# Gated cross-attention with an 8-expert layer: preparing the next expert's tokens earlier, and splitting weights on other engines

**Profile.** The page is one execution under the profiler, slowest core; times in us unless marked ns, Lnnn a source line. Parts: engine busy times, 40 slices in busy tenths (PEclk is TensorE's granted clock), DMA queues, the critical chain, the costliest instruction groups (busy, mean ns, idle before and its releaser), DMA issues. The chain is left out here.

```text
span 3074.1 us, 47892 instructions
## 1 busy us (share of the span) xinstructions
PE 2908.6 (95%) x14607; PEld 2441.6 (79%) x14607; DVE 2066.7 (67%) x3913; ACT 1370.9 (45%) x3801; POOL 1337.2 (43%) x1269
## 2 busy tenths in 40 slices
PE   8899999999999999999937989999998999999898
PEld 7788888888888888888836878778787877878786
DVE  6567667777667777667645585866768576676754
ACT  5455555555555555555503333434334343433432
POOL 1433333333333333333334566464556646455652
PEclk9999999999999999999968999999999999999999
DMA  7211121112201122101121333243233324323322
GB/s 252 70 56 55 36 63 57 41 54 67 71 21 52 54 63 67 55 17 38 42 90 42 103 123 104 86 132 96 96 102 118 108 86 133 98 93 102 110 82 74
DMA packets 166050, 246.59 MB, mean 80 GB/s; under 512 B 37289, under 2 KB 82577, under 8 KB 165959
## 3 DMA queue, kind: packets, MB, share of 16 engines
q1 hardware_dynamic: 148551, 197.09, 20.4%
q0 software_dynamic: 17408, 48.48, 4.8%
HBM read 186.69 MB, written 60.75 MB: 80 GB/s over the span
## 5 line engine op out<-in xcount | busy, mean ns | idle before, releaser
L32 PE MATMUL psum<-wh,hT 128*128 128x512 f32 x3072 | 732.3, 396 | 13.8 <-DVE wh L1653 13.3
L1175 POOL TENSOR_TENSOR probs<-exp_scores,inv_sums 128x512 f32<-128x512 f32 (+1 forms) x512 | 349.1, 703 | 818.4 <-PE psum L630 462.0
L32 PEld LDWEIGHTS psum<-wh,hT 128*128 128x128 f32 x3072 | 584.9, 191 | 141.9 <-DVE wh L1653 10.7
L32 PE MATMUL psum<-xb,wa 128*128 128x512 f32 x2688 | 628.7, 392 | 41.4 <-POOL xb L1780 23.8
L32 PEld LDWEIGHTS psum<-xb,wa 128*128 128x128 f32 x2688 | 506.7, 189 | 153.3 <-issue 28.3
L824 ACT ACTIVATE exp_scores<-psum,neg_max 128x154 f32<-128x154 f32 x1024 | 383.3, 391 | 77.6 <-DVE neg_max L931 75.3
L32 PE MATMUL psum<-wo,attnT 128*128 128x512 f32 x1536 | 412.7, 404 | 1.4 <-DVE attnT L913 1.4
L32 PE MATMUL psum<-xT,wq 128*128 128x512 f32 x1536 | 383.3, 398 | 5.7 <-PEq L97 4.2
L32 PEld LDWEIGHTS psum<-xT,wq 128*128 128x128 f32 x1536 | 288.4, 189 | 74.6 <-issue 4.4
L32 PEld LDWEIGHTS psum<-wo,attnT 128*128 128x128 f32 x1536 | 270.6, 189 | 46.6 <-DVE attnT L913 1.8
L1773 POOL TENSOR_TENSOR wh<-w_raw,wh 128x512 fp32r<-128x512 f32 x128 | 176.2, 1392 | 244.6 <-DVE wh L1648 244.6
(11 more groups left out here) (176 smaller groups left out, 4215.4 us busy)
## 6 DMA issues: line engine op xcount, KB each, us to landing
w_raw<-in_L_ffn_w_dram SPq DMA_DIRECT2D x256, 256.0 KB, 2.7
w_raw<-in_L_ffn_w_dram SPq DMA_DIRECT2D x64, 512.0 KB, 4.1
x_in<-in_x_dram SPq DMA_DIRECT2D x16, 1024.0 KB, 5.1
partial<-in_x_dram SPq DMA_DIRECT2D x64, 256.0 KB, 2.7
x_dram<-x SPq DMA_DIRECT2D x16, 1024.0 KB, 5.1
out_dram<-x SPq DMA_DIRECT2D x16, 1024.0 KB, 7.1
values_dram<-stage SPq DMA_DIRECT2D x8, 640.0 KB, 4.6
keys_dram<-stage SPq DMA_DIRECT2D x4, 1232.0 KB, 8.0
```

The lines of the kernel that those rows point to most:

```text
L32: ins = pe.matmul(out, stationary(s), moving(m), start=first and n == 0, stop=last and n == len(PASSES) - 1, skip_group_check=added)
L1175: ins = pool.tensor_tensor(probs[:, cols].rearrange("p (h n) -> p h n", n=wide)[:, :, 0:n], exp_scores[:, u % 2, :, first:first + n], inv_ ...
```

**Old kernel.**

| | before |
|---|---|
| median of 3 runs | 3073.31 us (3071.28 to 3076.69) |
| profiled execution | 3075.78 us, span 3074.1 us |
| TensorE matmul (PE) busy | 2908.6 us, 95% |
| VectorE (DVE) busy | 2066.7 us, 67% |
| ScalarE (ACT) busy | 1370.9 us, 45% |
| GpSimd (POOL) busy | 1337.2 us, 43% |
| first work of the expert part (load of the slots) | 1588.40 us |
| first transposes of tokens | 1608.49 us |
| first up product | 1636.01 us |

**Reference program.**

```python
x = x + tanh(g_xattn) * xattn(layernorm(x), ctx, Wq, Wk, Wv, Wo, bo)   # x: (4, 2048, 512), 16 heads of 64, 154 context rows
x = x + tanh(g_ffn) * ffn(layernorm(x), router_w, w1, w2)

def ffn(x, router_w, w1, w2):            # E = 8 experts, D = 512, F = 2048, T = 8192 tokens, C = T / E = 1024
    probs = softmax(x_flat @ router_w)
    expert_idx = argmax(probs); gate = probs[expert_idx]
    pos = cumsum(onehot(expert_idx)) - 1 # place of the token in its expert
    keep = pos < C
    expert_in[expert_idx, pos] += x_flat * keep
    hidden = gelu(einsum('ecd,edf->ecf', expert_in, w1))
    expert_out = einsum('ecf,efd->ecd', hidden, w2)
    return expert_out[expert_idx, pos] * (gate * keep)
```

**Change tried.**

- The gathered tokens of the next expert have four buffers in place of two. All four are gathered, and their statistics and normalisation done, in the pairs of the first half.
- The high parts of w1 and of all chunks of w2 are made by ScalarE (before: VectorE made those of w1, and those of w2 in the first half).
- The low parts of w2 in the second half are made by VectorE and GpSimd in turn (before: all by VectorE); in the first half by GpSimd, as before.
- The sums of blocks of w1 and of x share one buffer in place of one each. w1 of pair 0 of the next expert is prepared in pair 6 of the first half, of pair 1 after down chunk 6 of the second half, of pair 2 at its end.
- The transposes come after down chunks 1, 4, 8 and 10 of the second half (before: 0, 3, 7, 10).
- At the entry, for expert 0, the transposes use all eight banks, and the sums of each tile are put in a place of their own in `kept`; two pairs of w1 are prepared ahead of the tokens.

```diff
-    xg = sb(stack, "xg", [P, 2, 2, D], F32)
+    xg = sb(stack, "xg", [P, TILES, 2, D], F32)
...
-    TRANSPOSES = (0, 3, 7, 10)
+    TRANSPOSES = (1, 4, 8, 10)
+    NEXT_W1 = 6
+    SCATTERS = (1, 2, 3, 5)
+    GATHERS = (9, 11, 12, 13)
...
+    def low_by_dve(j):
+        return j % 2 == 0 and not 2 <= j < FC + 2
...
-    def transposed_bank(t, half):
-        return 4 + 2 * (t % 2) + half
+    def transposed_bank(e, t, half):
+        return 2 * t + half if first(e) else 4 + 2 * (t % 2) + half
...
     @block.scalar
...
+        def w1_hi(e, p):
+            n = PAIRS * e + p
+            r = p % 2
+            act.wait_ge(raw1_loaded[r], 16 * (PAIRS // 2 * e + p // 2 + 1))
+            after(act, x_step, 4 * (n - 1))
+            act.activation(wa[:, r, HI, A11:A12 + 1, :, :].rearrange("p b c n -> p (b c) n"), raw1[:, r, :, 0:P],
+                           ACT.Copy).then_inc(wa_hi, 1)
+            act.activation(wa[:, r, HI, A22, :, :], raw1[:, r, HC:KC, P:2 * P], ACT.Copy).then_inc(wa_hi, 1)
+            act.wait_ge(s_step, 4 * n + 4)
+            act.activation(wa[:, r, HI, S1:S4 + 1, :, :].rearrange("p b c n -> p (b c n)"),
+                           w1_block_sums(e, p).rearrange("p b c n -> p (b c n)"), ACT.Copy).then_inc(wa_hi, 1)
+
+        def w2_hi_part(e, j):
+            act.wait_ge(raw2_loaded[j % 4], 16 * (CHUNKS // 4 * e + j // 4 + 1))
+            after(act, hT_used, CHUNKS * e + j - 3)
+            act.activation(wh2[:, j % 4, HI, :], raw2[:, j % 4, :], ACT.Copy).then_inc(w2_hi, 1)
...
         def expert(e, more):
-            for p in range(PAIRS - 1):
-                up_results(e, p + 1)
+            for p in range(PAIRS):
+                if 0 < p < PAIRS - 2:
+                    w1_hi(e, p + 2)
+                elif p + 2 == PAIRS and more:
+                    w1_hi(e + 1, 0)
+                w2_hi_part(e, 2 * p + 2)
+                w2_hi_part(e, 2 * p + 3)
+                if p + 1 < PAIRS:
+                    up_results(e, p + 1)
...
     @block.vector
...
         def expert(e, more):
             for p in range(PAIRS):
-                if p + 2 < PAIRS:
-                    w1_blocks(e, p + 2)
+                if 0 < p < PAIRS - 2:
+                    w1_sums(e, p + 2)
+                elif p + 2 == PAIRS and more:
+                    w1_sums(e + 1, 0)
+                if p == 0 and more:
+                    next_index(e + 1)
                 if p + 1 < PAIRS:
                     up_results(e, p + 1)
-                w2_chunk(e, 2 * p + 2)
-                w2_chunk(e, 2 * p + 3)
-                if p == 1:
+                if p == 2:
                     out_index(e)
-                if p == 2 and more:
-                    next_index(e + 1)
-                if p in (4, 5) and more:
-                    statistics(e + 1, p - 4)
-                if p in (5, 6) and more:
-                    normalise(e + 1, p - 5)
+                if 2 <= p < 2 + TILES and more:
+                    statistics(e + 1, p - 2)
+                if 3 <= p < 3 + TILES and more:
+                    normalise(e + 1, p - 3)
                 if p + 1 < PAIRS:
                     hidden_lo(e, p + 1)
...
                 for ahead in AHEAD(j):
                     if ahead < FC:
                         kept_lo(e, FC + ahead)
-                        w2_chunk_lo(e, FC + ahead)
-                    elif more and ahead < FC + 2:
-                        w2_chunk_lo(e + 1, ahead - FC)
+                        if low_by_dve(FC + ahead):
+                            w2_lo_part(e, FC + ahead)
+                    elif more and ahead == FC:
+                        w2_lo_part(e + 1, 0)
                 if more and j in TRANSPOSES:
                     block_sums(e + 1, TRANSPOSES.index(j))
                     blocks(e + 1, TRANSPOSES.index(j))
-                if j in (4, 6) and more:
-                    statistics(e + 1, j // 2)
-                if j in (5, 7) and more:
-                    normalise(e + 1, 2 if j == 5 else 3)
-                if j in (8, 11) and more:
-                    w1_blocks(e + 1, (j - 8) // 3)
+                if more and j == NEXT_W1:
+                    w1_sums(e + 1, 1)
             if more:
+                w1_sums(e + 1, 2)
                 up_results(e + 1, 0)
                 hidden_lo(e + 1, 0)
             outputs(e, 1)
```

More of the change, by code:

```diff
@@ L1238, in ffn_block @@
     wa = sb(stack, "wa", [P, 2, 2, 7, HC, P], F32R)
-    s_sum = sb(stack, "s_sum", [P, 4, HC, P], F32)
+    sums = sb(stack, "block_sums", [P, 4, HC, P], F32)
     xb = sb(stack, "xb", [P, 2, 7, HC, GN], F32R)
-    t_sum = sb(stack, "t_sum", [P, 4, HC, P], F32)
     x_upper = sb(stack, "x_upper", [P, HC, P], F32)
@@ L1254, in ffn_block @@
     coef = sb(stack, "coef", [P, SLOTS], U32)
-    xg = sb(stack, "xg", [P, 2, 2, D], F32)
+    xg = sb(stack, "xg", [P, TILES, 2, D], F32)
     rows = sb(stack, "rows", [P, TILES, D], F32)
[L1257 to L1260, removed]
+    stats2 = sb(stack, "stats2", [P, TILES, 2, 6], F32)
+    mean_var2 = sb(stack, "mean_var2", [P, TILES, 2, 2], F32)
+    var_eps2 = sb(stack, "var_eps2", [P, TILES, 2], F32)
+    rstd2 = sb(stack, "rstd2", [P, TILES, 2], F32)
     sem = lambda name: stack.enter_context(nc.semaphore(name))
@@ L1266, in ffn_block @@
     s_step, wa_hi, wa_lo = sem("s_step"), sem("wa_hi"), sem("wa_lo")
-    w2_hi_a, w2_lo_a, w2_hi_b, w2_lo_b = sem("w2_hi_a"), sem("w2_lo_a"), sem("w2_hi_b"), sem("w2_lo_b")
+    w2_hi, w2_lo_pool, w2_lo_dve = sem("w2_hi"), sem("w2_lo_pool"), sem("w2_lo_dve")
     next_ready, out_ready = sem("next_ready"), sem("out_ready")
-    xg_gathered = [[sem(f"xg_gathered{r}{h}") for h in range(2)] for r in range(2)]
-    first_gathered = [[sem(f"first_gathered{t}{h}") for h in range(2)] for t in range(2, TILES)]
+    xg_gathered = [[sem(f"xg_gathered{t}{h}") for h in range(2)] for t in range(TILES)]
     rows_gathered = [sem(f"rows_gathered{t}") for t in range(TILES)]
@@ L1291, in after, with first, w2_low, wait_w2_low @@
             engine.wait_ge(semaphore, value)
[L1293 to L1302, removed]
+    def first(e):
+        return isinstance(e, int) and e == 0
+    def low_by_dve(j):
+        return j % 2 == 0 and not 2 <= j < FC + 2
+    def w2_low(e, j):
+        if low_by_dve(j):
+            return w2_lo_dve, FC // 2 * e + 1 + (0 if j == 0 else (j - FC) // 2)
+        behind = j - 1 if j < FC + 2 else FC + 1 + (j - FC - 3) // 2
+        return w2_lo_pool, FC // 2 * 3 * e + 1 + behind
+    def wait_w2_low(engine, e, j):
         if j < 0:
             e, j = e - 1, j + CHUNKS
[L1306 to L1318, removed]
+        after(engine, *w2_low(e, j))
+    def w1_block_sums(e, p):
+        if first(e) and p == 1:
+            return kept[:, 2 * TILES:2 * TILES + 2, :].rearrange("p a (b c n) -> p (a b) c n", b=2, c=HC)
+        return sums[:, :, :, :]
+    def slot_sums(e, t):
+        if first(e):
+            return kept[:, 2 * t:2 * t + 2, :].rearrange("p a (b c n) -> p (a b) c n", b=2, c=HC)
+        return sums[:, :, :, :]
     def over_experts(engine, body):
@@ L1354, in expert @@
             for p in range(PAIRS):
-                if p + 2 < PAIRS:
+                if 0 < p < PAIRS - 2:
                     load_w1(e, p + 2)
-                elif more:
+                elif p and more:
                     load_w1(e + 1, p + 2 - PAIRS)
@@ L1365, in expert @@
                     load_w2(e + 1, j + 4 - CHUNKS)
+                if j == FC + NEXT_W1 and more:
+                    load_w1(e + 1, 2)
         load_w1(0, 0)
@@ L1370, in _ @@
             load_w2(0, j)
+        load_w1(0, 2)
         over_experts(sp, expert)
@@ L1378, in transposes @@
             pe.wait_ge(ln_normed, 2 * b + 2)
-            if t >= 2:
+            if not first(e):
                 pe.wait_ge(xb_lo, 2 * b - 2)
-            elif not (isinstance(e, int) and e == 0):
-                pe.wait_ge(gelu_done, 4 * PAIRS * e)
-                pe.wait_ge(xb_lo, 2 * b - 2)
+                if t < 2:
+                    pe.wait_ge(gelu_done, 4 * PAIRS * e)
             for half in range(2):
                 for c in range(KC):
-                    ins = pe.transpose(psum[:, transposed_bank(t, half), P * c:P * (c + 1)],
-                                       tile_rows(e, t)[:, half, P * c:P * (c + 1)], ident[:, :])
+                    ins = pe.transpose(psum[:, transposed_bank(e, t, half), P * c:P * (c + 1)],
+                                       xg[:, t, half, P * c:P * (c + 1)], ident[:, :])
                 ins.then_inc(xT_ready, 1)
@@ L1426, in down @@
             pe.wait_ge(hT_lo, g + 1)
-            w2_split(pe, e, j)
+            wait_w2_low(pe, e, j)
             for t in range(TILES):
@@ L1545, in expert @@
                     block_sums(e + 1, TRANSPOSES.index(j))
+                if more and j == NEXT_W1:
+                    w1_hi(e + 1, 1)
             if more:
                 up_results(e + 1, 0)
-        for t in range(TILES):
+                w1_hi(e + 1, 2)
```

(134 more changed lines are left out.)

41 lines of the change are left out of this document (18 added, 23 removed).

**Outcome.** The edit saved 1.8% of the run time.

The changed kernel takes 3017.23 us (median of 4 runs, 3016.57 to 3018.36) against 3072.30 us (4 runs, 3070.41 to 3076.69) for the kernel before: a ratio of 0.9819, with a 95% interval of 0.9802 to 0.9836. That is 55 us less.

A forecast was written before the change was run, and what follows sets the result against it. TensorE sets the pace in an expert's first half and loses time at changes of expert. 3073 - 68 (changes) - 9 (entry) + 15 (first-half price) = 3011 us, range 2982 to 3043.

The forecast's parts named there:

- The entry: At expert 0's entry, eight banks and sums kept apart let the four tiles overlap, taking 9 us off.
- The changes of expert: At seven changes of expert, most of 62 us waits and 20 us slower running go, 14 us stay: gain 68 us.
- 20 us of slow clock: TensorE runs slower after waits at changes of expert: estimated 3 us at each of seven, 20 us, most expected to go.
- Low parts of w2 on two engines: In the second half, half of w2's low parts leave VectorE, counted within the 68 us gain without a size of its own.
- The price in the first half: In first-half pairs, ScalarE's first copy comes about 0.7 us too late for TensorE in 21 pairs: 15 us lost.
- The feared slower outcome: ScalarE's copy 3 us late in six pairs of all eight experts: 144 us lost, about 3140 us; slower given 0.07.

**Why the prediction was right in its outcome, and which steps missed.**

**The main cause.** TensorE waited at each change of expert, in an expert's second half, for what VectorE does there in one order: the normalisation of two of the next expert's tiles, which stood for their gathered rows, and the low parts of w2 and of `kept` (the hidden values kept for the second half). Before the change TensorE waited 18.0 us at the transposes for normalised tokens, from 1640 us on, and VectorE 21.9 us for the rows:

```profile
L1578 DVE BATCH_NORM_STATS2 stats<-xg 128x6 f32<-128x512 f32 x56 | 36.7, 687 | 21.9 <-DMA xg<-x_dram,index_next 21.9
```

The change moves gathers, statistics and normalisation to the first half, where TensorE waits nowhere past the first expert's first pairs. With this move alone on the old kernel (four token buffers, one shared buffer for the sums) both waits were gone and the time fell from 3072.7 to 3038.1 us. The other way round, with the normalisation late again in the new kernel, the time rose from 3017.2 to 3049.7 us, and to 3086.4 us with the gathers late too. The amount of VectorE's work alone is not the cause: with all low parts of w2 in the second half given back to VectorE the kernel took 3008.2 us, with the high parts of w1 given back 3015.0 us.

**Where the 55 us come from.** About 35 us are this move. 12 us are the entry: the stretch from the last routing products to the first up product fell from 63.2 to 51.2 us by the traces (no run changes it alone, but it was 51 to 53 us in all four other runs that have the new entry and keep the subtractions, and 63.4 us in the run with the old one). The rest, about 9 us by difference, comes from the other parts of the change: with the normalisation move alone the up products at the changes still waited 30.0 us, in the whole change 4.3 us, while the waits of the down products rose from 12.0 to 21.0 us and their own time from 720.0 to 726.5 us. Which part spares the up products was not isolated. It is neither the turns at the low parts of w2 nor the high parts of w1 on ScalarE: with either undone the up products waited no more than 4.5 us. The earlier preparation of the next expert's w1, the new places of the transposes and the high parts of w2 on ScalarE remain. The parts do not simply add up: about 35 us hold on the old kernel, while late normalisation and gathers cost the new one 69 us.

**The entry: right, undersized.** I took 9 us off for eight banks and separate sums; the traces show 12.0 us, 3 us more.

**The changes of expert: right in kind, oversized.** I had expected 62 us of waits to fall to 14 and 20 us of slow clock to go, 68 us together. The waits fell from 61.9 to 25.3 us, and from the first up product to the end the gain was 48.0 us, so about 11 us of it is clock. The term was 20 us too large: 25 us of waits were left where I had left 14, and about 11 us of clock came back in place of 20. A part of that is that I counted work taken from VectorE and not what the work given to GpSimd does to it; the run with all low parts of w2 on VectorE sizes this part at about 10 us. The changed kernel's trace shows it, with GpSimd's and VectorE's rows side by side:

```profile
1781.17 2.84 POOL L1809 TENSOR_TENSOR wa<-block_sums,wa 128x1024 fp32r<-128x1024 f32 x1
...
1781.69 2.88 DVE L1724 TENSOR_TENSOR hT<-kept,hT 128x512 fp32r<-128x512 f32 x1
...
1783.98 1.73 POOL L1817 TENSOR_TENSOR wh<-w_raw,wh 128x512 fp32r<-128x512 f32 x1
1784.49 0.41 DVE L1643 TENSOR_TENSOR block_sums<-x_upper,psum 128x256 f32<-128x256 f32 x1
```

A subtraction of two SBUF tiles that takes 0.69 us otherwise lasts 2.88 us here and ends 0.56 us after GpSimd's (1784.57 and 1784.01), while one with an input in PSUM takes its 0.41 us beside GpSimd. The Trainium skill, page "SBUF — State Buffer", section "Who interferes with whom", says that a VectorE instruction with two SBUF inputs contends with a GpSimd instruction that reads SBUF, and not with one that only writes. This case agrees: with GpSimd's subtractions replaced by fills (those low parts left out) VectorE's low parts of `kept` fell from 1613 to 688 ns each, one that ran beside a fill took 0.69 us, every wait of TensorE past 1660 us for either engine went, and the time was 2974.0 us. The share of those 43 us that comes from the fills being shorter is not known.

**Low parts of w2 on two engines: the gain that I counted isn't there.** I counted half of these subtractions as relief. With all of them back on VectorE the kernel took 3008.2 us, 9 us less than with the turns. The low parts of `kept` and of w2 took VectorE 251.0 us then, and 262.6 us with half of w2's on GpSimd: what was taken away came back as stretched operations. In the kernel before, with all of them on VectorE, they had taken 260.6 us.

**The price in the first half: wrong.** I had taken ScalarE's first copy of a pair to come 0.7 us late in 21 pairs, 15 us. ScalarE's idle time before it did shrink from 5.16 us to between 0.67 us and none, but the 42 up products of such a pair still took 9.68 us. Where ScalarE had no idle time the copy started at 1874.74 us, 1.56 us after the products of its pair (1873.18). Before the change, with 5.16 us idle, it was the same: the copy at 1861.44 us and the products at

```profile
1859.88 9.68 PE L32 MATMUL psum<-xb,wa 128*128 128x512 f32 x42
```

With the high parts of w1 back on VectorE the kernel took 3015.0 us, no measurable difference. The feared slower outcome, copies 3 us late in all pairs, did not occur: TensorE waited for such a copy once, for 1.2 us, in the first expert. The 1.06 us that I took for w1's sums stood at the copies of the sums of tokens, of the same shape; those of w1 measured 1.06 us too.

**The sum.** I said 3011 and it is 3017 us. That is so near by luck: the 20 us too much at the changes were offset by the 15 us of a price that doesn't exist and 3 us too little at the entry. These leave 2 us; the later routing products of the profiled execution are 2.5 us, and the medians lie 2.4 us nearer to each other than the spans of the profiled executions.

**What stays open.** The new kernel with gathers and normalisation late (3086.4 us) is slower than the old one (3075.6 us, measured beside it) in spite of its better entry. From the first up product to the end it takes 1461.1 us against 1438.1 us, 23 us more. Which of the other moves costs that, the turns at w2 or the new order of transposes and of the shared sums, was not tried. About 10 us of the 20 us too much at the changes are not explained either.

**What to carry to other kernels.**

Where a fast stage and a starved stage alternate, look for work in the starved stage that needs only data known earlier, and pay the buffers for it; here one shared scratch buffer made the room, and the move brought 35 us with no work taken away. An in-order engine that stands for a gather delays all that is queued behind it, so the wait shows up at another operation: in the changed kernel the late gathers cost 37 us, with waits at the down products (65.1 us) and almost none at the transposes that need the rows (1.9 us). Before work is given to GpSimd to relieve VectorE, add what VectorE's subtractions of two SBUF tiles will lose beside it.

**What the runs showed of the hardware that was not expected.**

- Half of VectorE's low parts of w2 given to GpSimd did not shorten VectorE's time on low parts in the expert part: 262.6 us against 251.0 us for all of them on VectorE.
- What TensorE loses after waits could not be told from their lengths. With the normalisation move alone, two changes of expert had waits of about 0.7, 1.0 and 2.0 us in the same places; after them 36 products took 8.46 us in one (granted clock 1.00 from 2495.7 to 2513.3 us) and 10.07 us in the other (0.90 from 2146.9 to 2164.5 us):

```profile
2155.97 10.07 PE L32 MATMUL psum<-xb,wa 128*128 128x512 f32 x36 [1.98 <-POOL xb L1777]
...
2504.74 8.46 PE L32 MATMUL psum<-xb,wa 128*128 128x512 f32 x36 [1.98 <-POOL xb L1777]
```

- Before the change 24 products took 7.32 us after a wait of 1.87 us, at a granted clock of 0.77 of full speed (a mean of the full and the half level). Of the 34 us that the normalisation move alone brought, 14 us were clock and 20 us waits.
- Between changes of expert the granted clock was 1.00 (1813 to 1912 us of the changed kernel), in the stretch behind the 2.03 us wait 0.77.
